# Moving the last tile's measurement ahead of three of the post layer's four product groups, and turning the first half in one go

## The chip, the core and the metric

The kernel runs on one core of a Trainium2 chip. TensorE (PE) multiplies matrices and also transposes (a product with the identity), VectorE (DVE), ScalarE (ACT) and GpSimd (POOL) do the rest, and SyncE (SP) issues transfers. Each engine takes its instructions in the order of the program and waits on semaphores that the others count up. The metric is the device time of one execution in microseconds, the median of several runs.

## The reference

A batch of 1024 rows goes through two encoders, a complex attention and an interference stage, all of which the change leaves alone. Its last part is what is touched:

```python
mr = sup_r @ meas_Mr.T - sup_i @ meas_Mi.T
mi = sup_r @ meas_Mi.T + sup_i @ meas_Mr.T
amp = jnp.sqrt(mr ** 2 + mi ** 2)
out = jax.nn.gelu(_ln(amp @ post_W.T + post_b, post_g, post_be), approximate=False)
...
h = jnp.concatenate([z, r_x], axis=1)
h = jnp.maximum(h @ W_top1 + b_top1, 0.0)
h = jnp.maximum(h @ W_top2 + b_top2, 0.0)
y = h @ W_top3
```

Here `z` is `out`; `_ln` subtracts the mean of a row and divides by its standard deviation.

## The kernel before

All products are made of three fp32r matmuls per 128 x 128 block of weights: high times high, high times low, low times high. Each value is therefore kept as a high part (a rounded copy, written by ACT) and a low part (the rest, written by DVE).

The batch is cut in 8 tiles of 128 rows, or 2 halves of 4 tiles (`TPH` is 4, `DK` is 4, `LAST` is 7). The end of the kernel is the function `final_stage`, which runs once and is written out in a fixed order for each engine, without a planner. These are its steps:

- `measure(u)` on PE makes `mr` and `mi` in three banks: `acc_b` (12 matmuls), `acc_a` (12) and `acc_c` (24). Units 0 to 3 are the first half, 4 to 7 the first three tiles of the second half, 384 columns wide. Unit 8 (`LAST_U`) is the last tile alone, 512 columns wide. ACT and DVE make the amplitude of each in `amplitude(u, step)`: ACT copies bank b, squares bank c; DVE subtracts (`mr_done`), ACT squares, DVE adds, ACT takes the root.
- `post(half, ts)` on PE is `amp @ post_W.T`, one group of 12 matmuls (lines 1571 to 1573) for each tile `t`. The groups take the two banks `acc_a[0]` and `acc_a[1]` in turn, by the table `ROW`; `row_done` counts groups that are made. Unit 8 of the measurement uses `acc_a[0]` too.
- `add_bias(half, ts)` on DVE reads each group out of its bank (line 1938, `row_out`) and takes its statistics (line 1940). `layer_norm(half)` combines these, lets GpSimd raise the variances to the power -0.5 (line 1795), and normalises four rows (line 1952, `normed`).
- `turn_post(half, ks)` on PE transposes the normalised rows, 4 transposes for each of 4 column blocks (line 1565), in two banks `turn[0]` and `turn[1]` in turn. A turn waits until the low part of the turn two before it has been taken (`lo_done`).
- `gelu(half)` on ACT is, for each turn, a Gelu (line 1514) and a copy to the high part (line 1517). `gelu_low(half)` on DVE is the low part (line 1897). The high and low parts, `z_hi` and `z_lo`, lie in `a_in_sb_shared`.
- `turn_amp()` on PE transposes the amplitude of the last tile in `turn[0]` (line 1672). ACT and DVE then make the high and low part that the last post group, `post(1, range(3, TPH))`, needs.
- `top(half)` on PE is `z @ W_top1`, four groups of 12, with DVE adding the rest (line 1966). Both `turn_amp` and `top(0)` wait for `lo_done` of all four turns of the half.

The order on PE around the change: the transposes of the last tile's input (line 1605), four post groups of the first half, unit 8 of the measurement, two turns, two post groups of the second half, two turns, the third group, `turn_amp`, four top groups, the last post group. ACT's order is not touched by the change. DVE follows PE's order.

Of the kernel before, what the change touches and what calls it, by code (L numbers as in the profile page):

```python
# [26 lines left out]
TPH = HALF // P  # L27
TILES = B // P
KT = IN // P
DK = D // P  # L30
# [1107 lines left out]
def final_stage(nc, ctx, dram, consts):  # L1138
# [4 lines left out]
    def sem(name):  # L1143
        return ctx.enter_context(nc.semaphore(name))
# [83 lines left out]
    row_done, row_out = sem("row_done"), sem("row_out")  # L1228
# [14 lines left out]
    ROW = {}  # L1243
# [6 lines left out]
    def rows(half, t):  # L1250

        return (row0, row1)[half][:, t, :]
# [17 lines left out]
    def sup_place(c, tile):  # L1270

        return sups[1][c][:, :, :, (tile - TPH) * P:(tile - TPH + 1) * P]

    def width(u):

        return HALF if u < DK or u == LAST_U else THREE
# [30 lines left out]
    with nc.Block() as block:  # L1307
# [252 lines left out]
        def _(pe):  # L1560
            def turn_tile(i, g, src):

                pe.wait_ge(lo_done, g + i + 1)
                for t in range(TPH):
                    mm = pe.transpose(turn[i % 2][:, t * P:(t + 1) * P], src(t), ident)
                mm.then_inc(turned, 1)

            def product(bank, terms, done):

                for i, (s_hi, s_lo, m_hi, m_lo) in enumerate(terms):  # L1570
                    pe.matmul(bank, s_hi, m_hi, start=(i == 0), stop=False)  # L1571
                    pe.matmul(bank, s_hi, m_lo, start=False, stop=False)  # L1572
                    mm = pe.matmul(bank, s_lo, m_hi, start=False, stop=(i == len(terms) - 1))  # L1573
                mm.then_inc(done, 1)
# [24 lines left out]
            def turn_sup(tile):  # L1599
                pe.wait_ge(sup_ready, tile + 1)  # L1600
                if tile > 0:
                    pe.wait_ge(st_lo, 2 * tile)
                for r in range(2):
                    for k in range(DK):
                        mm = pe.transpose(turn[r][:, k * P:(k + 1) * P], sup[:, r, k * P:(k + 1) * P], ident)
                    mm.then_inc(st_turned, 1)

            def measure(u):

                half, j, n = u // DK, u % DK, width(u)  # L1610
                s = u % 2

                def meas(w, r):
                    if u == LAST_U:
                        hi, lo = [sup_place(c, LAST) for c in range(2)]
                        return [(hi[:, r, k, :], lo[:, r, k, :], meas_hi[:, :, w, k, :], meas_lo[:, :, w, k, :])
                                for k in range(DK)]
                    hi, lo = sups[half]
                    return [(meas_hi[:, j, w, k, :], meas_lo[:, j, w, k, :], hi[:, r, k, 0:n], lo[:, r, k, 0:n])
                            for k in range(DK)]  # L1620

                def bank(acc):
                    return acc[s][:, :].rearrange("p (j f) -> p j f", j=DK) if u == LAST_U else acc[s][:, 0:n]

                if u == 0:
                    pe.wait_ge(sup_in[0], 32)
                if u == DK:
                    pe.wait_ge(sup_in[1], 32)
                    pe.wait_ge(st_lo, 2 * LAST)
                if u == LAST_U:  # L1630
                    pe.wait_ge(st_lo, 2 * TILES)
                if half == 0:
                    pe.wait_ge(meas_in[j], 32)
                if u < 2:

                    pe.wait_ge(r_out, UNITS_ALL + u + 1)
                    pe.wait_ge(i_out, UNITS_ALL + u - 1)
                else:
                    pe.wait_ge(b_out, u - 1)
                product(bank(acc_b), meas(1, 1), b_done)  # L1640
                if u == LAST_U:
                    pe.wait_ge(row_out, ROW["post", 0, 2] + 1)
                elif u >= 2:
                    pe.wait_ge(mr_done, u - 1)
                product(bank(acc_a), meas(0, 0), a_done)
                if u >= 2:
                    pe.wait_ge(mi_done, u - 1)
                product(bank(acc_c), meas(1, 0) + meas(0, 1), c_done)

            def layer(kind, half, x_hi, x_lo, m_hi, m_lo, ts):  # L1650

                for t in ts:
                    r = ROW[kind, half, t]
                    if r < 2:
                        pe.wait_ge(mr_done, LAST_U)
                    else:
                        pe.wait_ge(row_out, r - 1)
                    if (kind, half, t) == ("post", 1, 0):
                        pe.wait_ge(mr_done, LAST_U + 1)
                    product(acc_a[r % 2][:, :], [(x_hi[:, k, t * P:(t + 1) * P], x_lo[:, k, t * P:(t + 1) * P],  # L1660
                                                  m_hi[:, k, :], m_lo[:, k, :]) for k in range(DK)], row_done)

            def post(half, ts=range(TPH)):
                pe.wait_ge(post_in, 32)
                pe.wait_ge(amp_lo_done, LAST_U + 1 if (half, ts[0]) == (1, TPH - 1) else (half + 1) * DK)
                layer("post", half, *amps[half], post_hi, post_lo, ts)

            def turn_amp():
                pe.wait_ge(amp_done, LAST_U + 1)
                pe.wait_ge(lo_done, TURN["z", 0] + DK + 2)  # L1670
                for k in range(DK):
                    mm = pe.transpose(turn[0][:, k * P:(k + 1) * P], mr[:, 0, k * P:(k + 1) * P], ident)
                mm.then_inc(st_turned, 1)

            def turn_post(half, ks=range(DK)):
                pe.wait_ge(normed, (half + 1) * TPH)
                for k in ks:
                    turn_tile(k, TURN["z", half], lambda t: rows(half, t)[:, k * P:(k + 1) * P])
# [36 lines left out]
            for u in range(DK):  # L1715
                measure(u)
                if u == 1:
                    turn_sup(LAST - 1)
            for u in range(DK, 2 * DK):
                measure(u)  # L1720
            turn_sup(LAST)
            post(0)
            measure(LAST_U)
            turn_post(0, range(2))
            post(1, range(2))
            turn_post(0, range(2, DK))
            post(1, range(2, 3))
            turn_amp()
            top(0)
            post(1, range(3, TPH))  # L1730
# [67 lines left out]
        def _(dve):  # L1798
# [96 lines left out]
            def turn_low(i, g, hi, lo):  # L1895
                dve.wait_ge(hi_done, g + i + 1)
                dve.tensor_tensor(lo, turn[i % 2][:, :], hi.bitcast(F32), ALU.subtract).then_inc(lo_done, 1)
# [33 lines left out]
            def add_bias(half, ts):  # L1931

                if half == 0:
                    dve.wait_ge(post_b_in, 16)
                for t in ts:
                    r = ROW["post", half, t]
                    dve.wait_ge(row_done, r + 1)
                    dve.tensor_tensor(rows(half, t), acc_a[r % 2][:, :], post_b[:, :], ALU.add).then_inc(row_out, 1)
                    dve.wait_ge(row_out, r + 1)
                    dve.bn_stats(stats[:, t, :], rows(half, t)).then_inc(stat_done, 1)  # L1940

            def layer_norm(half):
                dve.wait_ge(stat_done, (half + 1) * TPH)

                dve.wait_ge(normed, half * TPH)
                for t in range(TPH):
                    dve.bn_aggr(mv[:, t, :], stats[:, t, :]).then_inc(aggr_done, 1)
                dve.wait_ge(aggr_done, (half + 1) * TPH)
                dve.tensor_scalar(var_eps[:, :], mv[:, :, 1], EPS, None, ALU.add).then_inc(eps_done, 1)
                dve.wait_ge(rstd_done, half + 1)  # L1950
                for t in range(TPH):
                    dve.tensor_scalar(rows(half, t), rows(half, t), mv[:, t, 0:1], rstd[:, t:t + 1],
                                      ALU.subtract, ALU.mult).then_inc(normed, 1)

            def gelu_low(half, js=range(DK)):
                for j in js:
                    turn_low(j, TURN["z", half], z_hi[:, j, :], z_lo[:, j, :])
# [34 lines left out]
            amplitude(7, 1)  # L1992
            amplitude(7, 2)
            dve.wait_ge(cols_in, 48)
            add_bias(0, range(TPH))
            layer_norm(0)
            amplitude(LAST_U, 0)
            amplitude(LAST_U, 1)
            add_bias(1, range(1))
            gelu_low(0, range(1))  # L2000
            add_bias(1, range(1, 2))
            gelu_low(0, range(1, DK))
            add_bias(1, range(2, 3))
            last_amp_low()
            top(0)
            add_bias(1, range(3, TPH))
# [142 lines left out]
```

## Time and profile before

| what | before |
|---|---|
| median of 3 runs | 3099.55 us |
| lowest and highest | 3098.83 and 3099.91 us |
| the profiled execution | 3097.36 us |
| its span | 3095.6 us |
| mean granted clock of TensorE | 0.981 |
| PE busy | 2960.3 us (96% of the span) |
| DVE busy | 1346.5 us (43%) |
| ACT busy | 1078.4 us (35%) |
| POOL busy | 1041.3 us (34%) |

All times of rows are microseconds from the start of the span. A row of PE begins with the start and the duration of a matmul. Matmuls are pipelined, so the next starts before the former ends: the step from start to start is what a matmul costs, and its duration is how long one takes to come out. The granted clock is 1.00 at 2.4 GHz and 0.50 at 1.2 GHz.

### The profile page before, as it was taken

Reading aid. Unit: us, or ns where it says so; the run is one execution under the profiler, and the core shown is the slowest. Engines: PE = TensorE matmul, PEld = TensorE weight load, DVE = VectorE, ACT = ScalarE, POOL = GpSimd, SP = SyncE. Lnnn points to the kernel's source line nnn. Section 1 sums busy time; section 2 is a strip of 40 time slices with the busy share of each in tenths; the row PEclk is TensorE's granted clock in tenths of the full one; section 3 lists DMA queues with packets and bytes.
Section 4 is the critical chain, followed back from the end, with each engine's and each line's share of the span. In section 5 each row is a group of like instructions: output and inputs, shape, how many; then the busy total and the mean of one; then the engine's idle time right before and its main releaser. Section 6 shows DMA issues by size and latency. Waiting matters only on the chain. (4 is left out here: it accounts for less than half of the span.)

```text
span 3095.6 us, 38959 instructions
## 1 busy us (share of the span) xinstructions
PE 2960.3 (96%) x15084; PEld 2438.2 (79%) x15084; DVE 1346.5 (43%) x1975; ACT 1078.4 (35%) x1571; POOL 1041.3 (34%) x499
## 2 busy tenths in 40 slices
PE   8999999999999999999979999969999989999997
PEld 7787788878778778888858888857788778887785
DVE  2104344300110344330046665654545446999963
ACT  2112232212211223221232332332334335888852
POOL 4444444444444444444433333322525310000100
PEclk9999999999999999999989999988999999999999
DMA  4222223343332222333331011032354353333610
GB/s 171 99 102 96 92 98 116 108 171 127 108 113 96 101 92 92 122 102 124 120 136 43 30 42 42 3 112 85 129 195 176 124 185 129 109 123 100 217 69 14
DMA packets 129903, 333.50 MB, mean 108 GB/s; under 512 B 16114, under 2 KB 64242, under 8 KB 118516
## 3 DMA queue, kind: packets, MB, share of 16 engines
q1 hardware_dynamic: 119764, 282.46, 26.3%
q0 software_dynamic: 10016, 49.35, 4.7%
q8 instruction: 83, 1.36, 0.2%
q14 instruction: 40, 0.33, 0.0%
HBM read 263.09 MB, written 68.69 MB: 107 GB/s over the span
## 5 line engine op out<-in xcount | busy, mean ns | idle before, releaser
L248 POOL TENSOR_TENSOR w_lo<-raw,w_hi 128x1024 fp32r<-128x1024 f32 x272 | 656.8, 2415 | 880.8 <-ACT w_hi L212 880.8
L212 ACT ACTIVATE w_hi<-raw 128x1024 fp32r<-128x1024 f32 x272 | 288.6, 1061 | 1151.1 <-PE acc L283 1140.3
L281 PE MATMUL acc<-w_hi,a_hi 128*128 128x512 f32 x1152 | 457.2, 397 | 26.4 <-DVE a_lo L310 15.8
L282 PE MATMUL acc<-w_lo,a_hi 128*128 128x512 f32 x1152 | 450.6, 391 | 0.0
L283 PE MATMUL acc<-w_hi,a_lo 128*128 128x512 f32 x1152 | 450.4, 391 | 0.0
L281 PEld LDWEIGHTS acc<-w_hi,a_hi 128*128 128x128 f32 x1152 | 217.3, 189 | 82.2 <-issue 16.2
L283 PEld LDWEIGHTS acc<-w_hi,a_lo 128*128 128x128 f32 x1152 | 217.2, 189 | 46.5
L282 PEld LDWEIGHTS acc<-w_lo,a_hi 128*128 128x128 f32 x1152 | 217.5, 189 | 43.2
L579 PE MATMUL qk_acc<-s_hi,qk_hi 128*128 128x512 f32 x512 | 205.5, 401 | 23.1 <-POOL s_lo L546 19.6
L281 PE MATMUL acc<-b_hi,w_hi 128*128 128x512 f32 x512 | 203.3, 397 | 1.8 <-DVE hid_i L357 1.8
L581 PE MATMUL qk_acc<-s_hi,qk_lo 128*128 128x512 f32 x512 | 202.6, 396 | 0.0
L281 PE MATMUL acc<-a_hi,w_hi 128*128 128x512 f32 x512 | 200.0, 391 | 2.1 <-POOL w_lo L248 2.1
L580 PE MATMUL qk_acc<-s_lo,qk_hi 128*128 128x512 f32 x512 | 201.2, 393 | 0.0
L283 PE MATMUL acc<-a_hi,w_lo 128*128 128x512 f32 x512 | 200.1, 391 | 0.0
L282 PE MATMUL acc<-a_lo,w_hi 128*128 128x512 f32 x512 | 200.0, 391 | 0.0
L283 PE MATMUL acc<-b_hi,w_lo 128*128 128x512 f32 x512 | 199.8, 390 | 0.0
L282 PE MATMUL acc<-b_lo,w_hi 128*128 128x512 f32 x512 | 199.8, 390 | 0.0
L551 POOL TENSOR_SCALAR k_buf<-k_buf 128x1024 fp32r<-128x1024 f32 x32 | 88.8, 2774 | 302.0 <-DVE k_buf L616 302.0
L361 DVE TENSOR_SCALAR hid_i<-acc,b_cols_sb 128x512 f32 (+1 forms) x32 | 21.9, 746 | 330.4 <-PE acc L283 330.4
L357 DVE TENSOR_TENSOR hid_r<-acc,bias 128x512 f32 (+1 forms) x32 | 21.7, 679 | 316.5 <-PE acc L283 316.5
L968 POOL TENSOR_TENSOR blk<-wc_hi,mask 128x1024 fp32r<-128x1024 f32 x32 | 65.9, 2060 | 274.4 <-PE wo_acc0i L1031 204.7
L318 DVE TENSOR_SCALAR normed<-hid_i,mv,rstd 128x128 f32 (+1 forms) x128 | 98.2, 831 | 136.0 <-PE turn L294 133.7
(353 smaller groups left out, 6396.2 us busy)
## 6 DMA issues: line engine op xcount, KB each, us to landing
raw<-enc_w SPq DMA_DIRECT2D x272, 512.0 KB, 3.4
s_raw<-s_t SPq DMA_DIRECT2D x32, 1024.0 KB, 7.2
a_t<-a_out SPq DMA_DIRECT2D x64, 512.0 KB, 4.6
a_in_sb_shared<-a_t POOLq DMA_DIRECT2D x32, 1024.0 KB, 5.2
late_w<-piece SPq DMA_DIRECT2D x18, 512.0 KB, 5.3
hid_r<-x_t SPq DMA_DIRECT2D x8, 1024.0 KB, 9.1
s_t<-hid_r SPq DMA_DIRECT2D x32, 256.0 KB, 3.6
s_t<-hid_i SPq DMA_DIRECT2D x32, 256.0 KB, 3.7
```

The source lines that it names most:

```text
L212: act.activation(w_hi[:, u % 2], raw[:, u % 2], ACT.Copy).then_inc(w_hi_done, 1)
L248: pool.tensor_tensor(w_lo[:, u % 2], raw[:, u % 2], w_hi[:, u % 2], ALU.subtract).then_inc(raw_free, 1)
L281: pe.matmul(acc[t][:, :], s_hi, m_hi, start=(k == 0), stop=False)
L282: pe.matmul(acc[t][:, :], s_hi, m_lo, start=False, stop=False)
L283: mm = pe.matmul(acc[t][:, :], s_lo, m_hi, start=False, stop=(k == KT - 1))
L318: dve.tensor_scalar(normed[:, t, :], hid[turn_enc][:, t, bass.ds(c * 512 + jj * P, P)], mv[:, t, 0:1], rstd[:, t:t + 1], ALU.subtract, ALU ...
L361: dve.tensor_scalar(hid[enc][:, bass.ds(c, 1), :].rearrange("p k (q n b) -> p (k q) n b", n=N, b=P // 4)[:, :, t, :], acc[t][:, :].rearran ...
L551: pool.tensor_scalar(k_buf[:, u % 2, :, 2], k_buf[:, u % 2, :, 0].bitcast(F32), -1.0, None, ALU.mult).then_inc(neg_done, 1)
L579: pe.matmul(out, x_hi, y_hi, start=(k == 0), stop=False)
L580: pe.matmul(out, x_hi, y_lo, start=False, stop=False)
L581: mm = pe.matmul(out, x_lo, y_hi, start=False, stop=(k == DK - 1))
L968: ins = pool.tensor_tensor(blk[:, c, g % 2].rearrange("p h (n b) -> p h n b", n=N), x.unsqueeze(3).broadcast_to([P, HEADS, N, G]), mask.un ...
```

## The change

Two orders are rewritten, one on PE and one on DVE, and two waits go with them. On PE the measurement of the last tile moves from behind the four post groups of the first half to behind the first of them. The four turns of the first half, which stood in two pairs between groups of the second half, stand together behind the third group of the second half. On DVE the reading of rows and the norm follow that. The wait ahead of the measurement's second product asks for the first post row instead of the third. The wait for the measurement's own reading of `acc_a[0]` moves to the next group that writes this bank, the third of the first half.

```diff
@@ measure
                 if u == LAST_U:
-                    pe.wait_ge(row_out, ROW["post", 0, 2] + 1)
+                    pe.wait_ge(row_out, ROW["post", 0, 0] + 1)
@@ layer
-                    if (kind, half, t) == ("post", 1, 0):
+                    if (kind, half, t) == ("post", 0, 2):
                         pe.wait_ge(mr_done, LAST_U + 1)
@@ order on PE
             turn_sup(LAST)
-            post(0)
+            post(0, range(1))
             measure(LAST_U)
-            turn_post(0, range(2))
-            post(1, range(2))
-            turn_post(0, range(2, DK))
-            post(1, range(2, 3))
+            post(0, range(1, TPH))
+            post(1, range(3))
+            turn_post(0)
             turn_amp()
             top(0)
@@ order on DVE
             dve.wait_ge(cols_in, 48)
-            add_bias(0, range(TPH))
-            layer_norm(0)
+            add_bias(0, range(1))
             amplitude(LAST_U, 0)
             amplitude(LAST_U, 1)
-            add_bias(1, range(1))
-            gelu_low(0, range(1))
-            add_bias(1, range(1, 2))
-            gelu_low(0, range(1, DK))
-            add_bias(1, range(2, 3))
+            add_bias(0, range(1, TPH))
+            layer_norm(0)
+            add_bias(1, range(3))
+            gelu_low(0)
             last_amp_low()
```

PE, around the turns of the first half, as a piece of the difference. `f_turn0` and `f_turn1` are the two banks of turns, `row0` the rows of the first half, `turned_sup` and `amp1_lo` the second half's amplitudes, `mr` the last tile's amplitude and `a_in_sb_shared` the first half's `z`.

```order
 L1573 MATMUL f_acc_a1<-int_w0_shared,amp1_lo 128x512
-L1565 MATMUL f_turn0<-ident,row0 128x128 x4
-L1565 MATMUL f_turn1<-ident,row0 128x128 x4
 L1571 MATMUL f_acc_a0<-int_w0_shared,turned_sup 128x512
 L1572 MATMUL f_acc_a0<-int_w0_shared,turned_sup 128x512
...
 L1573 MATMUL f_acc_a0<-int_w0_shared,amp1_lo 128x512
+L1565 MATMUL f_turn0<-ident,row0 128x128 x4
+L1565 MATMUL f_turn1<-ident,row0 128x128 x4
+L1565 MATMUL f_turn0<-ident,row0 128x128 x4
+L1565 MATMUL f_turn1<-ident,row0 128x128 x4
 L1672 MATMUL f_turn0<-ident,mr 128x128 x4
 L1571 MATMUL f_acc_a1<-int_w0_shared,a_in_sb_shared 128x512
```

The two turns that had a product group behind them now stand with the other two directly ahead of `turn_amp` and the top layer.

DVE before, from the norm of the first half to the top layer:

```order
L1952 TENSOR_SCALAR row<-row,post_mv,post_rstd 128x512 x4
L1916 TENSOR_TENSOR mr<-f_acc_a,mr 128x512
L1920 TENSOR_TENSOR mr<-mr,mi 128x512
L1938 TENSOR_TENSOR row<-f_acc_a,post_b_sb 128x512
L1940 BN_STATS post_stats<-row 128x6
L1897 TENSOR_TENSOR a_in_sb_shared<-f_turn,a_in_sb_shared 128x512
L1938 TENSOR_TENSOR row<-f_acc_a,post_b_sb 128x512
L1940 BN_STATS post_stats<-row 128x6
L1897 TENSOR_TENSOR a_in_sb_shared<-f_turn,a_in_sb_shared 128x512 x3
```

And now, the same engine and place (line numbers are one lower in the changed file):

```order
L1948 TENSOR_SCALAR post_var<-post_mv 128x4
L1951 TENSOR_SCALAR row<-row,post_mv,post_rstd 128x512 x4
L1937 TENSOR_TENSOR row<-f_acc_a,post_b_sb 128x512
L1939 BN_STATS post_stats<-row 128x6
L1937 TENSOR_TENSOR row<-f_acc_a,post_b_sb 128x512
L1939 BN_STATS post_stats<-row 128x6
L1937 TENSOR_TENSOR row<-f_acc_a,post_b_sb 128x512
L1939 BN_STATS post_stats<-row 128x6
L1896 TENSOR_TENSOR a_in_sb_shared<-f_turn,a_in_sb_shared 128x512 x4
```

The measurement's two operations have moved ahead of the norm, the norm stands directly ahead of the reading of the second half's rows, and the low parts of the turns come behind all three of these.

## Rows read from the trace of the kernel before

**Rows 1.** The page, part 1: busy time, share of the span and instructions by engine.

```profile
PE 2960.3 (96%) x15084; PEld 2438.2 (79%) x15084; DVE 1346.5 (43%) x1975; ACT 1078.4 (35%) x1571; POOL 1041.3 (34%) x499
```

**Rows 2.** Windows: stretch, length, busy by engine, PEclk, DMA share, GB/s.

```profile
3017.40:3029.70 12.30, 10.63 (x56) 8.73 (x55) 6.16 (x10) 8.32 (x12) 0.00 (x0) 1.00 0.00 0
3029.70:3043.60 13.90, 13.90 (x64) 11.39 (x63) 4.62 (x7) 0.60 (x1) 0.00 (x0) 1.00 0.06 12
```

**Rows 3.** Timeline of PE: start, duration, operation, count, [idle before <- releaser].

```profile
2995.22 0.48 PE L1571 MATMUL f_acc_a<-int_w_shared,amp_hi 128*128 128x512 f32 x1
...
3003.67 0.39 PE L1571 MATMUL f_acc_a<-int_w_shared,amp_hi 128*128 128x512 f32 x1
...
3006.46 0.39 PE L1571 MATMUL f_acc_b<-meas_hi,sup_hi 128*128 128x512 f32 x1
...
3017.37 1.03 PE L1565 MATMUL f_turn<-ident,row 128*128 128x128 f32 x8
3018.16 0.48 PE L1571 MATMUL f_acc_a<-int_w_shared,turned_sup 128*128 128x512 f32 x1
...
3023.82 0.60 PE L1565 MATMUL f_turn<-ident,row 128*128 128x128 f32 x4
3026.08 0.66 PE L1565 MATMUL f_turn<-ident,row 128*128 128x128 f32 x4 [1.67 <-DVE a_in_sb_shared L1897]
3026.49 0.48 PE L1571 MATMUL f_acc_a<-int_w_shared,turned_sup 128*128 128x512 f32 x1
...
3029.37 0.60 PE L1672 MATMUL f_turn<-ident,mr 128*128 128x128 f32 x4
3029.73 0.49 PE L1571 MATMUL f_acc_a<-int_w_shared,a_in_sb_shared 128*128 128x512 f32 x1
```

**Rows 4.** Timeline of DVE: fourth post row, norm, low parts of the turns.

```profile
3006.66 0.69 DVE L1938 TENSOR_TENSOR row<-f_acc_a,post_b_sb 128x512 f32<-128x512 f32 x1 [1.37 <-PE f_acc_a L1573]
...
3009.83 1.92 DVE L1952 TENSOR_SCALAR row<-row,post_mv,post_rstd 128x512 f32<-128x512 f32 x4 [1.13 <-POOL post_rstd L1795]
...
3022.87 0.69 DVE L1897 TENSOR_TENSOR a_in_sb_shared<-f_turn,a_in_sb_shared 128x512 fp32r<-128x512 f32 x1 [0.21 <-ACT a_in_sb_shared L1517]
...
3025.35 1.27 DVE L1897 TENSOR_TENSOR a_in_sb_shared<-f_turn,a_in_sb_shared 128x512 fp32r<-128x512 f32 x2
```

**Rows 5.** Timeline of ACT: table load and Gelus of the first half.

```profile
3020.16 1.28 ACT L1514 ACT_TABLE_LOAD   x1
3021.46 0.75 ACT L1514 ACTIVATE f_turn<-f_turn,post_cols_sb 128x512 f32<-128x512 f32 x1
...
3022.74 0.74 ACT L1514 ACTIVATE f_turn<-f_turn,post_cols_sb 128x512 f32<-128x512 f32 x1
...
3024.45 0.75 ACT L1514 ACTIVATE f_turn<-f_turn,post_cols_sb 128x512 f32<-128x512 f32 x1 [0.34 <-PE f_turn L1565]
```

**Rows 6.** Timeline of PE, turns near the kernel's end and the products behind.

```profile
3056.73 1.12 PE L1565 MATMUL f_turn<-ident,row 128*128 128x128 f32 x4 [0.15 <-DVE a_in_sb_shared L1897]
3057.50 0.78 PE L1571 MATMUL f_acc_b<-h_hi,top_hi 128*128 128x512 f32 x1
...
3078.66 1.10 PE L1565 MATMUL f_turn<-ident,row 128*128 128x128 f32 x8 [0.78 <-DVE row L1966]
3080.80 1.26 PE L1565 MATMUL f_turn<-ident,row 128*128 128x128 f32 x8 [1.04 <-DVE h_lo L1971]
3083.67 0.76 PE L1571 MATMUL f_acc_b<-h_hi,top_hi 128*128 128x512 f32 x1 [1.61 <-DVE h_lo L1971]
...
3086.69 0.41 PE L1572 MATMUL f_acc_b<-h_lo,top_hi 128*128 128x512 f32 x1
```

**Rows 7.** Windows, the stretch in which those products begin.

```profile
3082.00:3085.00 3.00, 1.39 (x4) 1.16 (x4) 1.29 (x2) 0.68 (x2) 0.00 (x0) 0.69 0.00 0
```

**Rows 8.** Timeline of PE, after the gap at 2954: first and sixteenth matmul.

```profile
2958.79 0.66 PE L1571 MATMUL f_acc_b<-sup_hi,meas_hi 128*128 128x384 f32 x1 [4.40 <-ACT mr L1482]
...
2963.71 0.34 PE L1571 MATMUL f_acc_a<-sup_hi,meas_hi 128*128 128x384 f32 x1
```

## The prediction

> **What bounds the kernel now.** I read four views, from coarse to fine. The profile's page says that TensorE (PE) is busy for 96% of the span [rows 1]. The windows table then shows where it isn't: from 3017.4 to 3029.7 us PE works 10.63 of 12.30 us, from 3029.7 to 3043.6 it has no gap, and the granted clock is 1.00 in both [rows 2]. The timeline of PE [rows 3] shows that the loss in the first of these stretches is one wait of 1.67 us, ahead of the fourth turn of the first half. Otherwise the whole stretch that the change touches, from the first post group at 2995.22 to the first top group at 3029.73, is PE work back to back. So an edit here is worth what it adds to or takes from PE's gaps, and after 3029.73 PE goes on in order, so a shift of the first top group is a shift of the end. The timelines of VectorE [rows 4] and ScalarE [rows 5] give the durations of the work that PE would wait for.
>
> **What stays.** No instruction is added or removed: the same 12-matmul groups, 16 + 4 transposes, activations and vector operations run. In rows 3, four post groups take 3006.46 - 2995.22 = 11.24 us, with 2.79 us for one (3003.67 to 3006.46), and the measurement of the last tile takes 3017.37 - 3006.46 = 10.91. In the new order the same 22.15 us run as group, measurement, three groups, and end at 3017.37 again, if none of the moved waits bites.
>
> **Moved waits ahead of 3017.37, costed at nothing.** The measurement's second product now needs only the first post row read out. A row is read out 2.99 + 0.69 us after its group's first matmul [rows 3, 4], here 2995.22 + 3.68 = 2998.9. The product comes behind two pieces of 12 matmuls, at 2995.22 + 2 x 2.79 = 3000.8, so 1.9 us later. The third post group now waits until VectorE has taken the measurement's bank: about 3.7 us behind 3000.8 is 3004.5, and PE is there at 3011.8, behind the measurement's double product and the second post group. On ScalarE the measurement's steps come earlier and nothing stands behind them but the table load for Gelu (1.28 us). It stands ahead of the activation that waits, and in the rows it ran before the first Gelu with no gap [rows 5]. Now it runs some 8 us earlier in ScalarE's idle time: no cost, and no gain, since no one waited for it. GpSimd's power follows the norm, with nothing else queued. No DMA moves by itself.
>
> **The norm now comes late.** This is the first cost. The last post group of the first half now starts at 3017.37 - 2.79 = 3014.58, so its row is added at 3017.57. From that start to the end of the four normalising operations VectorE and GpSimd need 3009.83 + 1.92 - 3006.66 = 5.09 us [rows 4], to 3022.66. Only then does VectorE read the first row of the second half, to 3023.35. PE's third group of the second half uses the same bank and waits for that; it would be due at 3017.37 + 2 x 2.79 = 3022.95. It starts at about 3023.39, allowing 0.04 for the signal: **0.44 us** of wait. Its bounds are 0 and the 0.7 us of one more vector operation. Before, the measurement and the first turns hid the norm completely.
>
> **The turns are no longer hidden.** This is the main cost. Before, the 16 transposes were cut in two pieces with product groups between them. Now they stand behind the third group, from s = 3023.39 + 2.79 = 3026.18, with turn_amp and the top layer behind them, and turn_amp waits for all four low parts. Two banks serve four turns, so turn 2 waits until VectorE has emptied bank 0. The pieces: from a turn's first transpose to its Gelu 0.63 us (3023.82 to 3024.45), 0.69 when PE comes out of a wait (0.66 instead of 0.60 for four); Gelu to Gelu 1.28 (3021.46 to 3022.74); Gelu to the start of the low part 1.41 (3021.46 to 3022.87); the low part 0.69 [rows 3 to 5]. So:
> Turn 0: Gelu s+0.63, low part s+2.04 to 2.73.
> Turn 1: Gelu s+1.91, low part s+3.32 to 4.01.
> Turn 2: PE s+2.77, Gelu s+3.46, low part s+4.87 to 5.56.
> Turn 3: PE s+4.05, Gelu s+4.74, low part s+6.15 to 6.84.
> turn_amp starts at s+6.88 and the first top group 0.41 later (3026.08 to 3026.49), at s+7.29 = 3033.47. Before it was 3029.73: **+3.74 us**, the 0.44 of the norm included. As a balance, with gaps counted from step to step: the old wait of 1.9 goes (1.67 in its row), 5.7 us of new ones come (2.0, 0.9 and 2.4 behind the turns, 0.44 ahead), and 0.1 is saved where groups no longer follow transposes. VectorE's reading of the third row of the second half, due from s+0.2 with its statistics, ends at about s+1.7, before the first low part.
>
> **TensorE's clock.** From s+0.8 to s+6.9 PE would do nothing but eight transposes. The nearest rows are at the end of the kernel: 16 transposes in two batches with gaps of 0.78, 1.04 and 1.61 us, and then the next product began at the lower level, 1.2 GHz; the granted clock is 0.69 over 3082 to 3085 [rows 6, 7]. Its first seven matmul steps took 3086.69 - 3083.67 = 3.02 us, at 2.4 GHz 7 x 2.79 / 12 = 1.63: 1.39 lost. Four slow transposes before a product take 3057.50 - 3056.73 = 0.77 instead of 0.41: 0.36 lost. I take both, **+1.75 us**, as the new pause is emptier than that of those rows. Bounds: 0 if the clock stays, and for the other end the slow stretch after the 4.40 us gap that ends at 2958.79, where 15 matmuls of 384 columns took 4.92 us, to 2963.71 [rows 8]. Fifteen 512-column matmuls would lose 15 x (0.43 - 0.23) = 3.0 us.
> The Trainium skill ("TensorE: Matmul & The Clock Gate", section "Why this matters for your kernels") advises to avoid long idle gaps between bursts of matmuls. Read as a rule on single gaps it would leave the clock up here, since none of the new ones is as long as the 4.40 us of rows 8, and give 3103.3. The trace speaks against that reading: gaps of at most 1.61 us went before a drop [rows 6].
>
> **Sum.** 3.74 + 1.75 = 5.5 us. The profiled execution took 3097.36 us with a span of 3095.6, so 1.76 lies around the span. On that run the forecast is 3102.9. The median of the runs shown is 3099.55, with 3098.83 to 3099.91, some 2.2 above the profiled one. The shift is in the span alone, so I add it to the median: **3105.0 us**, +0.18%. About 0.2% (6.2 us, so 3093.35 to 3105.75) is what a measurement of this kernel can tell from no change.
>
> **Rivals.** First, the clock stays at 2.4 GHz: only +3.74, **3103.3**. For it: after the 1.67 us gap the clock is 1.00 [rows 2, 3], and none of the new gaps is much longer. Against: rows 6. Chance 0.14.
> Second, ending slower beyond 0.2%: the clock falls early in the pause and stays low well into the top layer. Then turns 2 and 3 take 1.12 instead of 0.66 each (+0.92), turn_amp +0.36, and 15 matmuls lose 3.0: 3.74 + 4.3 = 8.0, **3107.6**. The point from which it decides is a clock loss of 6.2 - 3.74 = 2.5 us, that is turn_amp slow and 11 slow matmuls. For it: rows 8. Against: after the restart at 3083.67 only the first seven steps, 3 us, were slow [rows 6]. Chance 0.26.
> Third, the turning chain stays hidden and the old wait of 1.67 us goes: the change then does what its form suggests, and gives 3099.55 - 1.7 = **3097.9**. It needs turn_amp or the top groups to run before the last low part, and the wait ahead of turn_amp names that part. I see nothing that gets round it. Chance 0.05.
>
> **How the numbers follow.** The forecast case, 3104 to 3106, has 0.55. Range: the low end is the first rival without the norm's wait, 3102.8; the high end is the second, 3107.6. That leaves the third and the outer edges out, under 2 in 10. Within 0.2% lie the forecast case but for its upper edge, the first and the third rival and a little of the second: 0.70. Slower by more: 0.28. Faster by more than 0.2% would need 6 us, more than all gaps here: 0.02.
>
> **What would show it.** In the changed kernel's timeline of PE: the measurement at about 2998, with no wait ahead of its second product; the third group of the second half after a wait of 0 to 0.7 us on VectorE's row; then 8 transposes, and three waits of about 2.0, 0.9 and 2.4 us, released by VectorE's low parts; turn_amp some 6.9 us behind the first transpose; the first top matmuls 0.43 us apart for 2 to 4 us, granted clock 0.5 there. After that each row stands as far from the end as before. I would be wrong if the clock stays 1.00 through the pause, if it also falls elsewhere, if the table load shows up behind the first turn (+1.28), or if the wait ahead of the third group is over 1 us. The later slow stretches (after 3049 and 3083) may come at other points, by up to a microsecond either way.

## The result, and the profile after

The changed kernel takes 3105.62 us, the median of 18 runs (3103.24 to 3107.33). The kernel before takes 3098.82 us in 18 runs (3095.61 to 3100.09), 0.7 less than the 3099.55 of the three runs that the forecast started from. The ratio is 1.0023, with a 95% interval of 1.0016 to 1.0030. So the change costs 6.8 us, where 5.5 were forecast (3105.0, range 3102.8 to 3107.6). The 6.8 us lie a little beyond the 0.2%, or 6.2 us, that the forecast took as the bound of no change, on the side that had a chance of 0.28. The interval, 5.0 to 9.3 us, includes the 0.2%. The profiled execution took 3105.09 us with a span of 3102.5, before 3097.36 and 3095.6: 6.9 us in the span.

First the timeline of PE, from the first post group to the first turn of the top layer's output (start, duration, operation, count, idle before and its releaser), the counterpart of [rows 3]:

```profile
2995.29 0.48 PE L1571 MATMUL f_acc_a<-int_w_shared,amp_hi 128*128 128x512 f32 x1
...
2998.17 0.39 PE L1571 MATMUL f_acc_b<-meas_hi,sup_hi 128*128 128x512 f32 x1
...
3000.91 0.39 PE L1571 MATMUL f_acc_a<-meas_hi,sup_hi 128*128 128x512 f32 x1
...
3009.07 0.39 PE L1571 MATMUL f_acc_a<-int_w_shared,amp_hi 128*128 128x512 f32 x1
...
3023.41 0.50 PE L1571 MATMUL f_acc_a<-int_w_shared,turned_sup 128*128 128x512 f32 x1 [0.18 <-DVE row L1937]
...
3026.31 1.03 PE L1565 MATMUL f_turn<-ident,row 128*128 128x128 f32 x8
3029.11 0.66 PE L1565 MATMUL f_turn<-ident,row 128*128 128x128 f32 x4 [1.76 <-DVE a_in_sb_shared L1896]
3030.38 0.66 PE L1565 MATMUL f_turn<-ident,row 128*128 128x128 f32 x4 [0.61 <-DVE a_in_sb_shared L1896]
3033.32 1.09 PE L1672 MATMUL f_turn<-ident,mr 128*128 128x128 f32 x4 [2.29 <-DVE a_in_sb_shared L1896]
3034.06 0.78 PE L1571 MATMUL f_acc_a<-int_w_shared,a_in_sb_shared 128*128 128x512 f32 x1
3034.63 0.63 PE L1572 MATMUL f_acc_a<-int_w_shared,a_in_sb_shared 128*128 128x512 f32 x1
...
3038.90 0.42 PE L1573 MATMUL f_acc_a<-int_w_shared,a_in_sb_shared 128*128 128x512 f32 x1
3039.16 0.40 PE L1571 MATMUL f_acc_a<-int_w_shared,a_in_sb_shared 128*128 128x512 f32 x1
...
3050.14 0.60 PE L1565 MATMUL f_turn<-ident,row 128*128 128x128 f32 x4
```

The reader is to see four things. The measurement (from 2998.17) runs with no wait on either side, its second product at 3000.91. The third group of the second half waits for VectorE's row. Behind the first eight transposes come the three pauses, all released by the low parts (line 1896). And the first top group, from 3034.06, takes 5.10 us to the next, where a group takes 2.79 at 2.4 GHz.

VectorE, the norm and what comes behind it, the counterpart of [rows 4]:

```profile
3017.66 0.69 DVE L1937 TENSOR_TENSOR row<-f_acc_a,post_b_sb 128x512 f32<-128x512 f32 x1 [1.38 <-PE f_acc_a L1573]
...
3020.84 1.92 DVE L1951 TENSOR_SCALAR row<-row,post_mv,post_rstd 128x512 f32<-128x512 f32 x4 [1.14 <-POOL post_rstd L1794]
3022.67 0.69 DVE L1937 TENSOR_TENSOR row<-f_acc_a,post_b_sb 128x512 f32<-128x512 f32 x1
...
3028.36 0.69 DVE L1896 TENSOR_TENSOR a_in_sb_shared<-f_turn,a_in_sb_shared 128x512 fp32r<-128x512 f32 x1 [0.43 <-ACT a_in_sb_shared L1517]
3029.63 0.69 DVE L1896 TENSOR_TENSOR a_in_sb_shared<-f_turn,a_in_sb_shared 128x512 fp32r<-128x512 f32 x1 [0.58 <-ACT a_in_sb_shared L1517]
3031.21 0.69 DVE L1896 TENSOR_TENSOR a_in_sb_shared<-f_turn,a_in_sb_shared 128x512 fp32r<-128x512 f32 x1 [0.89 <-ACT a_in_sb_shared L1517]
3032.48 0.69 DVE L1896 TENSOR_TENSOR a_in_sb_shared<-f_turn,a_in_sb_shared 128x512 fp32r<-128x512 f32 x1 [0.58 <-ACT a_in_sb_shared L1517]
```

With s = 3026.31, the low parts begin at s+2.05, 3.32, 4.90 and 6.17; the working said s+2.04, 3.32, 4.87 and 6.15.

ScalarE, the counterpart of [rows 5]:

```profile
3011.87 1.28 ACT L1514 ACT_TABLE_LOAD   x1
3026.95 0.75 ACT L1514 ACTIVATE f_turn<-f_turn,post_cols_sb 128x512 f32<-128x512 f32 x1 [13.80 <-PE f_turn L1565]
```

The table for Gelu is loaded 15 us before it is used, so the load costs nothing.

Last, PE in the windows view (stretch, length, busy time by engine in the order PE, PEld, DVE, ACT, POOL, then the granted clock, DMA share, GB/s), the counterpart of [rows 2]:

```profile
3017.50:3026.30 8.80, 8.62 (x37) 6.61 (x36) 6.43 (x15) 0.00 (x0) 1.02 (x1) 1.00 0.00 0
3026.30:3034.10 7.80, 3.14 (x22) 2.44 (x20) 4.15 (x6) 5.17 (x8) 0.00 (x0) 0.87 0.00 0
3034.10:3039.20 5.10, 5.10 (x15) 3.99 (x14) 0.69 (x1) 0.60 (x1) 0.00 (x0) 0.53 0.00 0
3039.20:3050.20 11.00, 11.00 (x50) 9.00 (x49) 2.77 (x4) 0.00 (x0) 0.00 (x0) 1.00 0.07 13
```

PE works 3.14 of 7.80 us around the turns, and in the first top group the clock is 0.53, close to its level of 1.2 GHz.

### The profile page after: what moved, and what is told of

Same layout as the page of the kernel before. It is cut to its first block and busy times, and to the rows that moved or that the text cites. A ratio compares the mean times of both kernels' runs of the same rounds, so it can differ in the third digit from the quotient of the medians.

```text
span 3102.5 us, 38959 instructions
## 1 busy us (share of the span) xinstructions
PE 2963.2 (96%) x15084; PEld 2441.3 (79%) x15084; DVE 1346.2 (43%) x1975; ACT 1078.5 (35%) x1571; POOL 1042.2 (34%) x499
```

## The experiments

Executions differ by up to 3.7 us before they reach this place: the first post group began between 2994.3 and 2998.0 us in the profiles. So traces are compared by distances from the first matmul of the first post group: D1 to the first turn of the top layer's output, D2 to the end of the span. D1 is the changed stretch with the four top groups and the last post group behind it. Each D1 and D2 is that of one profiled execution.

| kernel | median us | ratio to before, 95% | D1 | D2 |
|---|---|---|---|---|
| before | 3098.82 | | 48.3 | 100.4 |
| changed | 3105.62 | 1.0023, 1.0016 to 1.0030 | 54.9 | 107.2 |
| turns joined only | 3105.51 | 1.0022, 1.0013 to 1.0031 | 54.4 | 106.9 |
| measurement moved only | 3109.07 | 1.0032, 1.0020 to 1.0044 | 56.4 | 110.4 |
| changed, first two turns a group earlier | 3101.97 | 1.0014, 1.0005 to 1.0023 | 51.4 | 103.7 |
| changed, pauses filled | 3102.32 | 1.0015, 1.0006 to 1.0024 | 52.2 | 105.6 |
| changed, last pause filled | 3105.41 | 1.0019, 1.0010 to 1.0028 | 52.2 | 105.5 |
| before, last post group between top groups | 3097.96 | 0.9993, 0.9984 to 1.0002 | 49.4 | 98.7 |
| and turns between second products | 3093.01 | 0.9979, 0.9970 to 0.9988 | 49.4 | 95.7 |
| the change on that | 3101.64 | 1.0007, 0.9998 to 1.0016 | 56.0 | 102.4 |
| turns between second products, low part ahead of row | 3094.51 | 0.9986, 0.9977 to 0.9995 | 48.2 | 90.3 and 95.4 |
| and the end's pauses filled | 3089.85 | 0.9971, 0.9960 to 0.9982 | 48.2 | 90.3 |

Each row's ratio is to the kernel before as it ran beside it: 3098.62 us for the four rows behind the changed kernel, 3099.06 for the next four, 3099.24 for the last two. The last row but one has a D2 for each of two profiles.

### The turns joined, the measurement left in its place

```diff
             post(0)
             measure(LAST_U)
-            turn_post(0, range(2))
-            post(1, range(2))
-            turn_post(0, range(2, DK))
-            post(1, range(2, 3))
+            post(1, range(3))
+            turn_post(0)
```

VectorE's order follows in the same way, with its norm where it was.

> The measurement of the last tile stays behind all four post groups of the first half; only the four turns are put together behind the third group of the second half. My theory (the pause behind the turns carries nearly the whole cost): the norm is hidden again, so the third group begins at about 3022.95 without a wait, the first top group at about 3033.0 instead of 3029.7 (+3.3 us), and with TensorE at 1.2 GHz for the first top group another 2.3 to 2.6 us: 5.5 to 6 us above before. Rival (the move of the measurement carries the cost): within 1 us of before.

It takes 3105.51 us, as long as the changed kernel. In its trace the third group has no wait, and the turns have those of the changed kernel:

```profile
3030.34 0.66 PE L1565 MATMUL f_turn<-ident,row 128*128 128x128 f32 x4 [1.76 <-DVE a_in_sb_shared L1895]
3031.61 0.66 PE L1565 MATMUL f_turn<-ident,row 128*128 128x128 f32 x4 [0.61 <-DVE a_in_sb_shared L1895]
3034.56 1.09 PE L1672 MATMUL f_turn<-ident,mr 128*128 128x128 f32 x4 [2.29 <-DVE a_in_sb_shared L1895]
```

D1 is 0.4 us shorter than that of the changed kernel: that is the price of the norm that came late, forecast at 0.44. It is read from one trace of each; the medians, 0.1 us apart, are too coarse for it. All the rest, 6.1 of 6.5 us, comes with the joined turns. The rival falls.

### The measurement moved, the turns left in pairs

```diff
             post(0, range(1, TPH))
-            post(1, range(3))
-            turn_post(0)
+            turn_post(0, range(2))
+            post(1, range(2))
+            turn_post(0, range(2, DK))
+            post(1, range(2, 3))
```

This is against the changed kernel.

> The measurement is moved as in the change, the turns stay in two pairs between the groups of the second half as before. My theory: the norm of the first half lost its cover, so the first turn waits from 3017.4 to about 3022.7, 5.3 us, and the rest runs as before, with the clock perhaps low for a few us behind that wait: 5 to 8 us above before, so the joined turns are also what pays for the moved measurement. Rival (the move of the measurement is free by itself, as PE's work is only reordered): within 1 us of before.

3109.07 us, 10.4 above the kernel before beside it and the longest of all. The median is above the range expected, 5 to 8 us; D1 grows by 8.1, about the upper end of it. The first turn waits for the norm, and comes out of that wait with the slow clock:

```profile
3024.23 1.97 PE L1565 MATMUL f_turn<-ident,row 128*128 128x128 f32 x8 [5.18 <-DVE row L1953]
3025.86 0.78 PE L1571 MATMUL f_acc_a<-int_w_shared,turned_sup 128*128 128x512 f32 x1
3026.43 0.63 PE L1572 MATMUL f_acc_a<-int_w_shared,turned_sup 128*128 128x512 f32 x1
```

So the moved measurement is not free by itself: it was the norm's cover. In the changed kernel three groups of the second half stand in for it, and these are then missing between the turns. By D1 the moved measurement alone costs 8.1 us, the joined turns alone 6.1, and both together 6.5: joining the turns takes back most of what the moved measurement costs.

### The first two turns a group earlier

```diff
-            post(1, range(3))
-            turn_post(0)
+            post(1, range(2))
+            turn_post(0, range(2))
+            post(1, range(2, 3))
+            turn_post(0, range(2, DK))
```

> As the changed kernel, but the first two turns stand one group earlier, ahead of the third group of the second half; turns 2 and 3 stand behind it. My theory (what costs is that nothing covers the chain of Gelu and low parts): one group of 2.8 us covers the first two turns' chain, the first top group begins at about 3031.1 instead of 3034.1, and the clock falls seldom or later, as PE's longest pause is about 3 us: 1.5 to 3.5 us above before, 3 to 5 below the changed kernel. Rival (it is the order of the measurement or the norm): within 1 us of the changed kernel.

3101.97 us, 3.6 below the changed kernel and 3.4 above the kernel before beside it. Both lie within what was expected, 3 to 5 below and 1.5 to 3.5 above. One group of 2.8 us between the turns leaves one pause of three:

```profile
3023.03 1.03 PE L1565 MATMUL f_turn<-ident,row 128*128 128x128 f32 x8
...
3026.68 1.07 PE L1565 MATMUL f_turn<-ident,row 128*128 128x128 f32 x8
3030.84 0.63 PE L1672 MATMUL f_turn<-ident,mr 128*128 128x128 f32 x4 [3.08 <-DVE a_in_sb_shared L1898]
3031.22 0.47 PE L1571 MATMUL f_acc_a<-int_w_shared,a_in_sb_shared 128*128 128x512 f32 x1
```

The first top group begins 36.0 us behind the first post group, in the changed kernel 38.8. The rest of the cost is this pause, and the clock, which still falls behind it (4.42 us for the first top group).

### The pauses filled

```diff
+            def fill(count):
+                for i in range(count):
+                    pe.matmul(acc_c[1][:, :], post_hi[:, 0, 0:P], post_hi[:, 0, :], start=True, stop=True)
```

It is called with 8 ahead of turn 2, 3 ahead of turn 3 and 10 ahead of `turn_amp`. What these matmuls write is never read.

> As the changed kernel, with 21 matmuls of 512 columns that no one reads, into a bank that is free, put into the three pauses behind the turns (8, 3 and 10, which is 1.9, 0.7 and 2.3 us at 2.4 GHz). My theory (a third of the cost is TensorE's clock, which falls in the pause): turn_amp begins within 0.3 us of the changed kernel's, the granted clock stays 1.00, the first top group takes 2.8 instead of 5.1 us, and the time is 2 to 2.6 us below the changed kernel, some 4 to 4.5 above before. Rival (the slow first top group has another cause, or the pauses are no real idle time): the time is that of the changed kernel or up to 4.9 us above it.

3102.32 us, 3.3 below the changed kernel. The windows view over the first top group, first of the changed kernel, then of this one, shows why (PE's busy time is the first number behind the length; the granted clock is third from the end):

```profile
3032.50:3039.50 7.00, 6.18 (x18) 5.06 (x19) 1.41 (x3) 0.60 (x1) 0.00 (x0) 0.54 0.00 0
```

```profile
3032.50:3039.50 7.00, 7.00 (x34) 5.57 (x33) 2.10 (x4) 0.60 (x1) 0.00 (x0) 1.00 0.00 0
```

In the same 7 us PE does 34 matmuls, three of them fillers, in place of 18. `turn_amp` begins 7.01 us behind the first transpose in both (3033.32 - 3026.31; 3033.06 - 3026.05), so the chain on ScalarE and VectorE is untouched, and D1 falls by 2.6 us. That is the clock's share in this stretch: 0.35 in `turn_amp` and 2.3 in the first top group. What is left, 3.9 us of D1, is the bare wait, forecast at 3.74.

Only 1.6 of the 2.6 us are left in D2. Behind the last turns the slow clock lasts longer in this execution: the first group of the last products takes 5.26 us, in the changed kernel 4.28. First the start of this group and of the next in the changed kernel, then in this one:

```profile
3090.44 0.76 PE L1571 MATMUL f_acc_b<-h_hi,top_hi 128*128 128x512 f32 x1 [1.62 <-DVE h_lo L1970]
...
3094.72 0.40 PE L1571 MATMUL f_acc_b<-h_hi,top_hi 128*128 128x512 f32 x1
```

```profile
3087.13 0.76 PE L1571 MATMUL f_acc_b<-h_hi,top_hi 128*128 128x512 f32 x1 [1.62 <-DVE h_lo L1977]
...
3092.39 0.63 PE L1571 MATMUL f_acc_b<-h_hi,top_hi 128*128 128x512 f32 x1
```

Whether the fillers bring this about or only this execution shows it is open; the medians are 3.3 us apart.

### Only the last pause filled

The calls ahead of turns 2 and 3 are left out, and eight matmuls stand ahead of `turn_amp`.

> As the changed kernel with eight idle-time matmuls of 512 columns (1.9 us) in the last pause alone, behind turn 3. My theory (the clock follows what TensorE did in the whole pause, and 1.9 us at the end of it is enough to end the slow stretch sooner, but the 3.5 us ahead of it are still nearly empty): the clock may fall early in the pause and be up again in the first top group; 0.5 to 2.6 us below the changed kernel. Rival (only an unbroken pause counts): the clock never falls, as the longest unbroken pause is then 2.0 us, and the time is that of the kernel with all pauses filled.

The median is that of the changed kernel, below which 0.5 to 2.6 us were expected. But the profile shows the clock at 1.00 and D1 at 52.2, as with all pauses filled:

```profile
3036.40:3039.20 2.80, 2.80 (x15) 2.33 (x13) 0.69 (x1) 0.60 (x1) 0.00 (x0) 1.00 0.00 0
```

So one of the two misleads, and a second profile of the same kernel was taken.

> The same kernel as e8_last_pause_filled, one more profile. In the first one the granted clock stayed 1.00 through the pauses of the changed stretch, yet the median of its timed runs was that of the changed kernel. If executions of one kernel differ in whether the clock falls there, this profile may show 0.50 in the first top group and a distance from the first post group to the first turn of the top output of 53 us or more instead of 52.2. If the clock always stays up, it is 52.2 again, and the timed runs are long for a reason outside the stretch.

The clock is up again, D1 again 52.2:

```profile
3034.10:3037.00 2.90, 2.46 (x14) 1.80 (x13) 1.36 (x2) 0.66 (x2) 0.00 (x0) 1.00 0.00 0
```

In both profiles this kernel was 1.7 to 2.7 us later than the changed kernel already at the first post group, where the two programs are still the same. D2 is 105.5 and 105.8, so 1.4 to 1.7 us below that of the changed kernel. The pauses of 1.76 and 0.61 us around turn 2 then did not bring the clock down; with the third pause empty, in the changed kernel, it fell. That the clock stayed up is what the rival said. Its reason, that only an unbroken pause counts, does not hold by the next kernel, where the clock falls behind shorter gaps.

Why the timed runs don't show the gain is open. The traces show two things that work against it: the offset upstream, and again 5.26 us for the first group of the last products. That executions differ can hardly explain the change of D1 itself: in the three profiles with joined turns and an empty last pause (the changed kernel, the turns joined only, and the change on the rewritten end below) `turn_amp` and eleven matmuls of the first top group ran at 1.2 GHz, and in the three with it filled none did.

### The other end: one post group between the top groups

Since pauses behind a chain cost what they last and more, I looked for those that the kernel before has. The longest behind the changed stretch is 4.90 us, ahead of the second pair of turns of the top layer's output, where VectorE is still in the norm of the second half:

```profile
3049.49 1.97 PE L1565 MATMUL f_turn<-ident,row 128*128 128x128 f32 x8 [4.90 <-DVE h_lo L1971]
```

```diff
             turn_amp()
-            top(0)
+            top(0, range(2))
             post(1, range(3, TPH))
+            top(0, range(2, TPH))
```

The table `ROW` and VectorE's order follow.

> The kernel before, with its last post group moved between the second and the third top group, so that the norm of the second half runs under two product groups. My theory (cost and gain here are pauses of TensorE behind a chain on VectorE and ScalarE, so covering one pays in full): the wait of 4.90 us behind the first two turns of the top layer's output goes, a wait of 0.8 us for the last top row comes, 3 to 5 us below before. Rival (the pause is bound by something else, or comes back behind the next turn): within 1 us of before.

3097.96 us, 1.1 below before, with an interval that includes no change: the 3 to 5 us expected did not come. The wait of 4.90 us is gone, and the second top layer's products begin 3.2 us earlier (59.07 us behind the first post group, before 62.28). But the clock falls in the shorter pauses too, and the first group of the last products takes 5.25 us in place of 4.19; D2 is 1.7 us shorter. The two batches of the top layer's turns, and the first of the second half's:

```profile
3045.57 1.09 PE L1565 MATMUL f_turn<-ident,row 128*128 128x128 f32 x8 [0.91 <-DVE row L1967]
3047.69 1.25 PE L1565 MATMUL f_turn<-ident,row 128*128 128x128 f32 x8 [1.04 <-DVE h_lo L1972]
3049.85 1.90 PE L1565 MATMUL f_turn<-ident,row 128*128 128x128 f32 x8 [0.91 <-DVE h_lo L1972]
```

The third row is at half the clock (1.90 us for eight transposes, where 1.03 to 1.25 is usual at 2.4 GHz), and none of the gaps since the product groups is above 1.04 us.

### The opposite of the change, where the kernel before joins four turns

```diff
             turn_top(0)
-            turn_post(1)
-            last_layers(0)
-            top(1)
+            turn_post(1, range(2))
+            second(0, range(1))
+            turn_post(1, range(2, DK))
+            second(0, range(1, 2))
+            top(1, range(1))
+            third(0)
+            top(1, range(1, TPH))
```

`second` and `third` are the two parts of `last_layers`: its 24 matmuls and the four small ones.

> As the kernel with the last post group between top groups, and further the second half's four turns in two pairs with one product group of the second top layer behind each, and the small third-layer product behind the first group of the second half's top layer. It is the opposite of the change, done at the place where the kernel before joins four turns. My theory: the chain behind these turns is hidden by 5.6 us of products: another 3 to 5 us less, 7 to 9 us below before. Rival: the products only wait elsewhere, within 1 us of the former kernel.

3093.01 us, ratio 0.9979 (0.9970 to 0.9988): 6.0 us below the kernel before beside it, where 7 to 9 were expected, and 5.0 below the former kernel, where 3 to 5 were. D2 falls by 3.0. Product groups between the turns pay here, though the trace shows less than the 6.1 us that joining them costs there.

### The change on this kernel

> The change itself, made on the kernel with both rewritten parts of the end. My theory: its cost is local, so it is the same here: 5.5 to 7 us above that kernel. Rival (the cost is made or taken back by what comes later, the slow clock of the end among it): under 3 us above it.

3101.64 us: 8.6 above the kernel it is made on by the medians, 6.6 in D1 and 6.7 in D2. The traces agree with the forecast that the cost is local; the medians lie above the 5.5 to 7 us expected, 2 us further apart than D1 and D2, and no trace shows why.

### The low part ahead of the row

```diff
             add_bias(1, range(1))
-            gelu_low(0, range(1))
+            gelu_low(0, range(2))
             add_bias(1, range(1, 2))
-            gelu_low(0, range(1, DK))
+            gelu_low(0, range(2, DK))
```

> As the kernel with the turns between the second products, and on VectorE the low part of turn 1 of the first half ahead of the reading of the second post row of the second half, instead of behind it. My theory: the wait of 1.67 us ahead of turn 3 is VectorE's order, not the chain itself, so turn 3 comes 1.2 us earlier and the wait shrinks to about 0.5 us: 1.2 us below the former kernel, 7 below before. Rival: the next wait takes it up, no difference.

The wait ahead of turn 3 is 0.48 in place of 1.67 us, and D1 falls by 1.2:

```profile
3026.27 0.66 PE L1571 MATMUL f_turn<-ident,row 128*128 128x128 f32 x4 [0.48 <-DVE a_in_sb_shared L1910]
```

The median, 3094.51, is not below the 3093.01 of the kernel with the turns between the second products, measured in another round, though the profiled execution is 6 us under it. So this too was profiled twice.

> The same kernel as e9_low_part_ahead_of_row, one more profile. The first one was the fastest of its runs, 6 us under their median, with the granted clock at 1.00 from 2964.9 to the end. If executions differ in whether the clock falls behind the turns, this profile shows a slow stretch there and a span 4 to 6 us longer; if not, the same clock and a span within 2 us.

The first profile, over the product behind the second half's first turns and over the last products:

```profile
3049.10:3054.00 4.90, 4.87 (x29) 4.17 (x30) 1.86 (x3) 3.44 (x6) 0.00 (x0) 1.00 0.02 3
3076.20:3083.00 6.80, 5.92 (x25) 4.52 (x26) 0.00 (x0) 1.38 (x2) 0.00 (x0) 1.00 0.00 0
```

The second:

```profile
3047.50:3053.00 5.50, 5.50 (x21) 4.54 (x20) 1.80 (x3) 2.58 (x4) 0.00 (x0) 0.64 0.01 3
3074.50:3082.00 7.50, 5.89 (x16) 4.55 (x15) 1.29 (x2) 0.96 (x3) 0.00 (x0) 0.56 0.00 0
```

One program and nearly the same waits, and the clock falls twice in one execution and never in the other: D2 is 95.4 and 90.3. So up to 5.1 us of this kernel's time are a matter of the execution. The changed stretch itself is the same in both, with D1 at 48.2. The edit saves 1.2 us of D1 in the trace; in the time it is hidden in this scatter.

### The end's pauses filled

On the kernel with the low part ahead of the row, `fill(3)` stands ahead of `turn_top`, `fill(4)` in its middle, and `fill(3)` and `fill(6)` behind the two calls.

> As the former kernel, with unread matmuls of 512 columns in the pauses of the end: 3, 4 and 3 around the turns of the first half's top output, 3, 4 and 6 around those of the second half's. My theory: the granted clock stays 1.00 from the first post group to the end; the first product groups behind the turns take 2.8 us instead of 4.0 and 5.3: 3 to 5 us below the former kernel. Rival (the fillers delay the turns by as much as the clock gives back, or the clock falls all the same): within 1 us of it.

3089.85 us, ratio 0.9971 (0.9960 to 0.9982), with the clock at 1.00 from the first post group on:

```profile
3042.50:3080.00 37.50, 36.01 (x171) 26.47 (x170) 11.60 (x18) 12.28 (x20) 0.00 (x0) 1.00 0.08 29
```

Its median is 4.7 us below that of the kernel without fillers, and its D2 of 90.3 is that of the execution there whose clock never fell. It is the fastest version here, 9.4 us below the kernel before beside it and 15.8 below the changed kernel.

## Why the prediction was right, and where it was short

**The moved waits ahead of 3017.37 cost nothing: right.** In the rows after, four groups and the measurement still follow each other without a gap. Neither the new place of the bank's wait nor the earlier table load shows up.

**The norm comes late, 0.44 us: right.** The third group's first matmul comes at 3023.41, 0.57 us behind the one before it (3022.84) in place of 0.23, so 0.34 us late. The kernel with the measurement in its old place is 0.4 us shorter in D1.

**The turns are no longer hidden, +3.74 us with the norm: right.** Each low part lay within 0.03 us of its place. `turn_amp` came 0.13 us later than worked out, 0.15 behind the last low part where 0.04 was allowed. With the clock held up by fillers, the bare cost is 3.9 us.

**TensorE's clock, +1.75 us: mis-sized.** This is the step that was short: it measured 2.6 us, by the difference of D1 between the changed kernel and the one with filled pauses. The 0.36 for `turn_amp` was right. The 1.39 for the product group came from [rows 6], where the slow clock ended after seven steps, 3.02 us. Here it took in eleven of the twelve, 4.84 us from 3034.06 to 3038.90, beyond the 2 to 4 us that the prediction named as its sign, and cost 5.10 - 2.79 = 2.3 us. The second rival had the other end, with 15 matmuls and turns 2 and 3 slow; these turns took 0.66 us each, so they were not. But `turn_amp` and eleven matmuls slow, a loss of 2.5 us, is just the point from which the prediction gave the case to that rival, and the cost of 6.8 us lies on its side of 0.2%. Behind later pauses the executions of one kernel differ in the length of the slow stretch, so a range was the better answer than one row.

**Behind the stretch, no difference: nearly right.** D2 grew by 6.8, D1 by 6.5. The remaining 0.3 us lies in the first product groups behind the later turns, which ran partly at 1.2 GHz in both kernels: 3.84 us in place of 3.64, and 4.28 in place of 4.19.

**The rule on single gaps.** The Trainium skill, "TensorE: Matmul & The Clock Gate", section "Why this matters for your kernels", warns of long idle gaps between bursts of matmuls. As a rule on single gaps it gave 3103.3, the first rival. The runs speak against that reading: the clock fell in the changed kernel with no gap above 2.29 us, and in the kernel with the last post group between top groups with none above 1.04 us between batches of eight transposes.

**The size, and some luck.** The forecast case was +0.18%, the result is +0.23%. The clock term was 0.9 us short, which is most of the 1.3 us that the cost of 6.8 exceeds the 5.5; the rest is within the interval. That the time itself, 3105.62, is only 0.6 us from the forecast 3105.0 is partly luck: the median before was 0.7 us lower in 18 runs than in the three that the forecast was added to.

## What to carry to other kernels

Where two engines hand a chain of small steps back to TensorE (transpose, activation, low part, next transpose), count the cover that each pair of steps has: one product group of 2.8 us put between the two pairs brought the first top group forward by its own length, and a group moved to cover something else is missing there. Ask of a moved step what it hid: the measurement hid the norm, and other groups then had to. Put a price on the clock for every new pause, from the longest slow stretch in the trace as well as from the nearest, and compare traces by distances inside the changed stretch when executions differ elsewhere.

## What was not expected of the hardware

The clock fell in pauses made of small gaps: in one kernel 0.91 and 1.04 us between batches of eight transposes were enough, while in another 1.76 and 0.61 us were not, where eight matmuls of 512 columns filled the third pause. The same program kept 2.4 GHz through all its pauses in one execution and lost it twice in another, with D2 5.1 us apart. Matmuls whose result no one reads, 21 in one kernel and 23 in another, were worth more than they cost: where they stood, the clock stayed at 1.00 and no turn came later by more than 0.1 us.
